# The last expert layer's results: rows added to an accumulator in DRAM by block, instead of gathered by token at the end

**Profiler page.** One profiled execution on the slowest core, in us unless ns is written; L12 is line 12 of the kernel. 1 busy time (PEld: TensorE's weight loads), 2 busy tenths in 40 slices (PEclk: granted clock), 3 DMA queues, 4 the chain that ended last, 5 costly groups with the idle time before them and its releaser, 6 DMA issues.

```text
span 1198.0 us, 18371 instructions
## 1 busy us (share of the span) xinstructions
PE 908.9 (76%) x5493; PEld 704.8 (59%) x5494; DVE 634.8 (53%) x1542; ACT 448.9 (37%) x940; POOL 547.7 (46%) x620
## 2 busy tenths in 40 slices
PE   3468888849879999999897028685868997899910
PEld 3357777746447777777675015362536785788810
DVE  6679999977634443323222344655643479333322
ACT  5559889934423333333233012123032331122200
POOL 7246656553135555555441775666301232433245
PEclk9789999979559999999989558787878999999965
DMA  8930000019115445444756733232102100222233
GB/s 248 210 80 2 0 0 0 1 62 385 60 40 154 145 144 151 143 145 149 241 114 146 273 98 114 70 121 74 48 0 69 55 1 1 79 89 89 76 94 129
DMA packets 65642, 122.88 MB, mean 103 GB/s; under 512 B 10176, under 2 KB 41408, under 8 KB 65440
## 3 DMA queue, kind: packets, MB, share of 16 engines
q1 hardware_dynamic: 48336, 74.84, 19.3%
q0 software_dynamic: 17232, 47.08, 14.9%
HBM read 80.59 MB, written 32.37 MB: 94 GB/s over the span
## 4 chain that ended last, share of the span: by engine, by line
PE 54%; DVE 20%; issue 7%; POOL 6%; DMA 5%; ACT 5%; SPq 2%; DVEq 0%; POOLq 0%; ACTq 0%
PE bank L885 13%; PE bank L1369 6%; PE bank L1890 4%; DVE ptl L610 4%; POOL yg L2081 3%; PE bank L864 3%; PE bank L1824 3%; PE bank L874 3%; PE bank L1390 3%; DVE rhid L1148 3%; PE bank L1872 3%; DVE nmax L602 2%; ACT rsil L988 2%; PE bank L1307 2%; PE bank L420 2%
## 5 line engine op out<-in xcount | busy, mean ns | idle before, releaser
L1220 POOL DMA_INDIRECT xg<-xn_rows,rowid x160 | 151.4, 946 | 173.4 <-PE bank L874 108.1
L885 PE MATMUL bank<-wres,xgt 128*128 x640 | 175.0, 397 | 9.2 <-DVE rhid L1148 3.7
L2081 POOL DMA_INDIRECT yg<-y_rows,slot x128 | 125.2, 978 | 74.0 <-issue 36.6
L885 PEld LDWEIGHTS bank<-wres,xgt 128*128 128x128 f32 x640 | 111.1, 193 | 49.0 <-issue 40.2
L1141 DVE COPY xgt<-bank 128x512 f32<-128x512 f32 x80 | 55.3, 692 | 147.3 <-PE bank L874 114.7
L538 ACT ACTIVATE prob<-bank,nmax 128x256 f32<-128x256 f32 x256 | 111.4, 510 | 7.7 <-DVE nmax L602 7.7
L420 PE MATMUL bank<-consts,prob 128*128 128x128 f32 x512 | 83.0, 286 | 35.3 <-DVE ptl L610 33.0
L602 DVE TENSOR_REDUCE nmax<-bank 128x2 f32<-128x512 f32 x128 | 87.8, 686 | 16.7 <-PE bank L407 16.2
L528 ACT ACTIVATE pth<-bank 128x512 f16<-128x512 f32 x128 | 80.0, 625 | 31.8 <-PE bank L420 31.5
L610 DVE TENSOR_TENSOR ptl<-bank,pth 128x512 f16<-128x512 f32 x128 | 87.3, 682 | 0.9 <-ACT pth L528 0.8
L906 PE MATMUL bank<-wres,rhidt 128*128 x320 | 83.3, 383 | 5.5 <-ACT rhidt L994 5.5
(11 more groups left out here) (261 smaller groups left out, 1967.4 us busy)
## 6 DMA issues: line engine op xcount, KB each, us to landing
y_rows<-yb SPq DMA_DIRECT2D x80, 256.0 KB, 2.8
kst<-khl SPq DMA_DIRECT2D x32, 224.0 KB, 5.4
wres<-in_w SPq DMA_DIRECT2D x2, 3072.0 KB, 17.4
wres<-in_w SPq DMA_DIRECT2D x1, 6144.0 KB, 34.6
wres<-in_w SPq DMA_DIRECT2D x4, 1536.0 KB, 14.4
y_rows<-yb SPq DMA_DIRECT2D x39, 128.0 KB, 2.1
xn_rows<-xn SPq DMA_DIRECT2D x8, 512.0 KB, 4.9
xg<-xn_rows,rowid POOLq DMA_INDIRECT x199, 3.0
```

The lines of the kernel that those rows point to most:

```text
L885: mm = pe.matmul(bank[2 + i % 2][:, s * DIM:(s + 1) * DIM], xgt0[:, i % 2, s, c, :], w[:, c], start=(c == 0), stop=(c == CH - 1), skip_gro ...
L1220: nc.gpsimd.indirect_dma_start(out=xg0[:, i % XG0, s, :], out_offset=None, in_=xn_rows0, in_offset=bass.IndirectOffsetOnAxis(ap=rowid0[:, ...
L2081: nc.gpsimd.indirect_dma_start(out=yg0[:, t % CG, k, :], out_offset=None, in_=y_rows0, in_offset=bass.IndirectOffsetOnAxis(ap=slot0[:, t, ...
```

**Timings so far.**

- median time: 1198.62 us
- time of the profiled execution: 1199.72 us
- its span: 1198.0 us
- TensorE busy: 908.9 us (76%)
- VectorE busy: 634.8 us (53%)
- GpSimd busy: 547.7 us (46%)
- the chain that ended last: PE 54%, DVE 20%, issue 7%, POOL 6%, DMA 5%
- granted TensorE clock, mean: 0.877

**Reference program.**

```python
def _L1_ffn_ref(x, gate_w, gate_bias, w1, w3, w2, sw1, sw3, sw2):   # xt: 2048 x 256
    scores = softmax(xt @ gate_w.T)
    _, idx = top_k(scores + gate_bias, 2)
    weights = take_along_axis(scores, idx, axis=1)
    y = zeros_like(xt)
    for e in range(8):
        gate_e = sum(where(idx == e, weights, 0.0), axis=1)
        h = silu(xt @ w1[e].T) * (xt @ w3[e].T)
        y = y + gate_e[:, None] * (h @ w2[e].T)
    z = silu(xt @ sw1.T) * (xt @ sw3.T) @ sw2.T          # the shared (dense) experts
    return y + z
x = x + tanh(g_ffn[1]) * _L1_ffn_ref(layernorm(x), ...)
```

**Patch.** A row of `xn_rows` now also holds the token's eight weights (0 where the expert isn't the token's), so the gather brings the weights along; rows are numbered from 1, row 0 is zero. VectorE takes a block's weight column by a small product and reduction, and multiplies the block's result by it as it leaves PSUM. `x` after the dense experts is stored to `acc_rows` in DRAM. GpSimd adds each block's 128 rows to `acc_rows` by an indirect DMA that adds; each adding DMA waits until the one before has landed, and rows that stand for no token go to 128 spare rows. The 39 stores to `y_rows`, the 32 gathers by token and the 32 multiply-adds are gone; at the end one DMA copies `acc_rows` to `out`, DRAM to DRAM. A gather of a block now waits for the copy of the block four before out of PSUM, not for its transposes.

```diff
+XROW = DIM + E1
-        xg = sb("xg", [P, XG, DIM], F32)
+        xg = sb("xg", [P, XG, XROW], F32)
             def rows():
-                nc.vector.tensor_copy(rowid[:, :], bank[3][:, 160:160 + BLOCKS1]).then_inc(r1["idx"], 1)
+                ids = bank[3][:, 160:160 + BLOCKS1]
+                link(nc.vector.tensor_scalar(spare[:, :], ids, 0.0, spare_row[:, 0:1], ALU.is_equal, ALU.mult))
+                nc.vector.tensor_tensor(addid[:, :], spare[:, :], ids, ALU.add)
+                nc.vector.tensor_copy(rowid[:, :], ids).then_inc(r1["idx"], 1)
             def rows_copy(j):
+                nc.vector.tensor_tensor_reduce(out=wprod[:, j % 4, :], in0=xg[:, j % XG, DIM:XROW], in1=expert_of[:, j, :],
+                                               scale=1.0, scalar=0.0, op0=ALU.mult, op1=ALU.add,
+                                               accum_out=wrow[:, j % 4:j % 4 + 1])
             def y_copy(j):
                 if j >= YS:
-                    dve.wait_ge(r1_yst[j % YS], 16 * (stored0(j % YS) + j // YS))
-                nc.vector.tensor_copy(yb[:, j % YS, :], bank[6 + j % 2][:, 0:DIM]).then_inc(r1["ys"], 1)
-            def combine(t0):
...
+                    dve.wait_ge(r1_add, 16 * (j - YS + 1))
+                nc.vector.tensor_scalar(yb[:, j % YS, :], bank[6 + j % 2][:, 0:DIM], wrow[:, j % 4:j % 4 + 1], None,
+                                        ALU.mult).then_inc(r1["ys"], 1)
         def moe1_pool(pool):
-            for j in range(BLOCKS1):
+            def gather(j):
                 if j >= XG:
-                    pool.wait_ge(r1["tr"], PAIRS0 + j - XG + 1)
+                    pool.wait_ge(r1["xt"], PAIRS0 + j - XG + 1)
                 nc.gpsimd.indirect_dma_start(
                     out=xg[:, j % XG, :], out_offset=None, in_=xn_rows,
                     in_offset=bass.IndirectOffsetOnAxis(ap=rowid[:, j:j + 1], axis=0)).then_inc(r1_xg[j % XG], 16)
-            for t in range(TILES):
-                for k in range(TOP1):
-                    nc.gpsimd.indirect_dma_start(
-                        out=yg[:, t % CG, k, :], out_offset=None, in_=y_rows,
...
+            def scatter_add(j):
+                pool.wait_ge(r1["ys"], PAIRS0 + j + 1)
+                if j:
+                    pool.wait_ge(r1_add, 16 * j)
+                else:
+                    pool.wait_ge(s_out, 16 * (BATCH + 1))
+                nc.gpsimd.indirect_dma_start(
+                    out=acc_rows, out_offset=bass.IndirectOffsetOnAxis(ap=addid[:, j:j + 1], axis=0),
+                    in_=yb[:, j % YS, :], in_offset=None, compute_op=ALU.add).then_inc(r1_add, 16)
+            for j in range(XG):
+                gather(j)
+            for j in range(XG, BLOCKS1 + XG + 2):
+                if j < BLOCKS1:
+                    gather(j)
+                if j >= XG + 2:
+                    scatter_add(j - XG - 2)
         def moe1_sync(sp):
-            for j in range(BLOCKS1):
-                sp.wait_ge(r1["ys"], PAIRS0 + j + 1)
-                sp.dma_start(y_rows[j * P:(j + 1) * P, :], yb[:, j % YS, :]).then_inc(r1_yst[j % YS], 16)
+            sp.wait_ge(m.rs, ROUTED1)
+            sp.dma_start(xn_rows[1:TOKENS + 1, DIM:XROW].rearrange("(p t) e -> p t e", t=TILES),
+                         selw[:, :, :]).then_inc(r1_xst, 16)
+            for b in range(BATCH):
+                sp.wait_ge(m.acc, Y1 + DENSE1 - BATCH + b + 1)
+                sp.dma_start(acc_rows[1:TOKENS + 1, :].rearrange("(p t) d -> p t d", t=TILES)[:, TPB * b:TPB * (b + 1), :],
+                             x[:, TPB * b:TPB * (b + 1), :]).then_inc(s_out, 16)
         # the end, on SyncE
-            for b in range(BATCH):
-                sp.wait_ge(r1["ca"], TILES + TPB * (b + 1))
-                sp.dma_start(out[:, b * TPB:(b + 1) * TPB, :], x[:, b * TPB:(b + 1) * TPB, :]).then_inc(s_out, 16)
+            sp.wait_ge(r1_add, 16 * BLOCKS1)
+            sp.dma_start(out, acc_rows[1:TOKENS + 1, :].rearrange("(p t) d -> p t d", t=TILES)).then_inc(s_out, 16)
```

More of the change, by code:

```diff
@@ L119, in gated_xattn_moe_kernel @@
         token = sb("token", [P, TILES], F32)
+        row_of = sb("row_of", [P, TILES], F32)
+        spare_row = sb("spare_row", [P, 1], F32)
+        zero_row = sb("zero_row", [1, XROW], F32)
         blockno = sb("blockno", [P, 2], F32)
@@ L214, in gated_xattn_moe_kernel @@
         row1 = sb("row1", [P, TILES, TOP1], F32, rt)
-        slot = sb("slot", [P, TILES, TOP1], U32, rt)
-        same = sb("same", [P, TILES, TOP1, E1], F32, rt)
-        wtop = sb("wtop", [P, TILES, TOP1], F32, rt)
+        expert_of = sb("expert_of", [P, BLOCKS1, E1], F32, rt)
+        wprod = sb("wprod", [P, 4, E1], F32, rt)
+        wrow = sb("wrow", [P, 4], F32, rt)
         rowhot = sb("rowhot", [P, TILES, TOP1, P], F16, rt)
@@ L223, in gated_xattn_moe_kernel @@
         rowid = sb("rowid", [P, BLOCKS1], U32, rt)
+        addid = sb("addid", [P, BLOCKS1], U32, rt)
+        spare = sb("spare", [P, BLOCKS1], F32, rt)
         yb = sb("yb", [P, YS, DIM], F32, rt)
-        yg = sb("yg", [P, CG, TOP1, DIM], F32, rt)
         wres = sb("wres", [P, U1 * E1, WCOLS], F32, rt)
@@ L323, in gated_xattn_moe_kernel @@
         STEPS0 = 53
+        ROUTED1 = STEPS0 + 12
         s_a1 = {n: sem("a1_" + n) for n in (
@@ L337, in gated_xattn_moe_kernel @@
         r1_xst = sem("r1_xn_stored")
+        r1_add = sem("r1_y_added")
         r1_xg = [sem(f"r1_rows_gathered{i}_") for i in range(XG)]
@@ L340, in gated_xattn_moe_kernel @@
         r1_yg = [sem(f"r1_y_gathered{i}_") for i in range(CG)]
-        xn_rows = nc.dram_tensor("xn_rows", [TOKENS, DIM], F32, kind="Internal").ap()
+        xn_rows = nc.dram_tensor("xn_rows", [TOKENS + 1, XROW], F32, kind="Internal").ap()
         xn_rows0 = nc.dram_tensor("xn_rows0", [TOKENS, DIM], F32, kind="Internal").ap()
         y_rows0 = nc.dram_tensor("y_rows0", [BLOCKS0 * P, DIM], F32, kind="Internal").ap()
-        y_rows = nc.dram_tensor("y_rows", [BLOCKS1 * P, DIM], F32, kind="Internal").ap()
+        acc_rows = nc.dram_tensor("acc_rows", [TOKENS + 1 + P, DIM], F32, kind="Internal").ap()
         block = ctx.enter_context(nc.Block())
@@ L781, in constants_pool @@
                            allow_small_or_imprecise_dtypes=True).then_inc(s_made, 1)
+            nc.gpsimd.iota(row_of[:, :], [[1, TILES]], base=1, channel_multiplier=TILES,
+                           allow_small_or_imprecise_dtypes=True).then_inc(s_made, 1)
+            nc.gpsimd.iota(spare_row[:, :], [[1, 1]], base=TOKENS + 1, channel_multiplier=1,
+                           allow_small_or_imprecise_dtypes=True).then_inc(s_made, 1)
+            nc.gpsimd.memset(zero_row[:, :], 0.0).then_inc(s_made, 1)
             nc.gpsimd.iota(blockno[:, :], [[P, 2]], base=0, channel_multiplier=1,
@@ L785, in constants_pool @@
                            allow_small_or_imprecise_dtypes=True).then_inc(s_made, 1)
-            nc.gpsimd.wait_ge(s_made, 6)
+            nc.gpsimd.wait_ge(s_made, 9)
             nc.gpsimd.tensor_copy(countk[:, :, :], count[:, :].unsqueeze(2).broadcast_to([P, BLOCKS0, TOP0])).then_inc(s_made, 1)
@@ L1156, in moe0_vector @@
             weights()
-            dve.wait_ge(s_made, 5)
+            dve.wait_ge(s_made, 8)
             starts()
@@ L1161, in moe0_vector @@
             experts()
-            dve.wait_ge(s_made, 7)
+            dve.wait_ge(s_made, 10)
             for t in range(TILES):
@@ L1329, in ranks @@
                 pe.wait_ge(r1["mask"], 2)
-                pe.wait_ge(s_made, 7)
+                pe.wait_ge(s_made, 10)
                 o = bank[3]
@@ L1549, in split @@
                 mine = top[:, :, 0:TOP1]
-                link(nc.vector.tensor_scalar(slot[:, :, :], mine, -1.0, None, ALU.add))
                 link(nc.vector.tensor_scalar(blk[:, :, :], mine, 1.0 / P, -1.0 / P - 0.5 + 1.0 / (2 * P), ALU.mult, ALU.add))
@@ L1559, in hot @@
                         nc.vector.tensor_scalar(rowhot[:, t, k, :], count[:, 1:P + 1], row1[:, t, k:k + 1],
-                                                token[:, t:t + 1], ALU.is_equal, ALU.mult)
+                                                row_of[:, t:t + 1], ALU.is_equal, ALU.mult)
                         op = nc.vector.tensor_scalar(blkhot[:, t, k, 0:BLOCKS1], count[:, 0:BLOCKS1], blk[:, t, k:k + 1], None,
@@ L1570, in experts @@
                                         ALU.mult).then_inc(r1["exp"], 1)
[L1572 to L1578, removed]
+                link(nc.vector.tensor_tensor(expert_of[:, :, :], count[:, 0:E1].unsqueeze(1).broadcast_to([P, BLOCKS1, E1]),
+                                             expf[:, :].unsqueeze(2).broadcast_to([P, BLOCKS1, E1]), ALU.is_equal))
             def rows():
                 dve.wait_ge(r1["ids"], TILES + 1)
-                nc.vector.tensor_copy(rowid[:, :], bank[3][:, 160:160 + BLOCKS1]).then_inc(r1["idx"], 1)
+                ids = bank[3][:, 160:160 + BLOCKS1]
```

(52 more changed lines are left out.)

**Outcome.** The kernel now needs 1.3% more time.

The changed kernel takes 1217.56 us in the median (10 runs, 1213.91 to 1224.54); the kernel before takes 1202.19 us in the runs made beside it. The ratio is 1.013, with a 95% interval of 1.0102 to 1.0158: slower by 1.3%, clear of the noise. The profiled execution has a span of 1216.6 us, 18.6 more than that of the kernel before.

The account below looks back on a forecast made before the run. The prediction took the serial adds to bound the blocks' stage: first add at 1030.7 us, 39 x 4.2 = 164 brings 1195, and final copy (13) plus program end (2) give 1210 us, range 1165 to 1250.

Parts of the forecast that it names:

- the 53 us tail of gathers by token: After the blocks' stage: gathers, multiply-adds and stores with TensorE idle, 1144.76 to 1198.0 us, which the change removes.
- a chain of their own: Blocks' stage: 39 adds, each waiting for the previous landing, pace it at 4.2 us a block against TensorE's 3.03.
- the price of one add: Blocks' stage: an add's issue to landing, bounded between 2.8 us (gather) and 4.9 (gather then store), middle 3.85.
- The forecast's other outcome: Blocks' stage: add costs no more than a gather, 3.1 us a block, 1167 us; faster by over 1% given 0.36.
- the wake of GpSimd: Blocks' stage, between an add's landing and the next add: 0.3 to 0.4 us, GpSimd's usual gap.
- A second term: Kernel's end: 2048 KB DRAM-to-DRAM copy, about 12 us scaled from weight loads, 13 with the fixed part, plus 2 to the end.
- the 1209.5 us of the sum: Whole kernel: first add at about 1030.7, 39 x 4.2 = 164 brings 1195, then copy and end, given as 1210 us.
- more buffers do not loosen the chain: Blocks' stage: gathers queue behind the adds, so TensorE is held to the adds' pace whatever the buffers.

**Why the forecast of 1210 us came out low, in the right direction.**

The forecast said: TensorE paces the blocks before; the change removes the 53 us tail of gathers by token; but the adds, each waiting for the one before, form a chain of their own that is slower than TensorE, so the time ends near 1210 us, slower being the likeliest outcome. The direction and the mechanism were right. The kernel takes 1217.56 us against 1202.19, a ratio of 1.013.

**The main cause is the serial wait between adding DMAs, times the price of one add.** An add takes 3.8 us from its start to its landing, and the next one starts nearly 0.8 us after that: 4.58 us a block for 39 blocks, where TensorE needed 3.03 before. That adds 59.5 us to the stage; the shorter tail gives back 40.9. With the odd blocks added to a second accumulator (its sum into the output left out), so that two adds may be in flight, the pace was 3.10 us and the kernel took 1160.32 us, with the same number and length of add instructions. The Trainium skill, in "DMA: Bandwidth & Descriptors", section "Rules for kernel authors", says that an accumulating DMA reads its destination and writes it later, so that another write in between is lost, and asks to wait for the earlier DMA's semaphore; the kernel's wait follows that rule, and no run here takes it away on one accumulator.

**The price of one add was well guessed, in part by luck.** The forecast put issue to landing between a gather (2.8 us) and a gather followed by a store (4.9), and took the middle, 3.85; it measured 3.8. Nothing but the bounds spoke for the middle, and the parts were not as thought: with the same DMA writing instead of adding (so that nothing is summed), landing came after 2.4 us and the time was 1168.45 us, so the addition itself costs 1.4 us, of which 0.6 lie in GpSimd's instruction (1.59 against 0.99 us). The forecast's other outcome, 1167 us if an add cost no more than a gather, fell with that price. The same page of the Trainium skill, section "Anatomy of one DMA", gives 2.0 us plus bytes / 436e3 for a DMA issued by GpSimd, which makes an estimate of 2.3 us for 128 KB. The plain write at 2.4 agrees; the gathers at 2.9 lie 0.6 above it, and the add at 3.8 lies 1.5 above it, so the formula does not price an adding DMA.

**The step that failed is the wake of GpSimd**, the time from an add's landing until GpSimd starts the next one. The forecast took 0.3 to 0.4 us for it, the usual gap between two of GpSimd's DMA instructions, and so 4.2 us a block. It measured 0.77, because two waits stand directly before each add, and the one for the landing is then an instruction of its own (which of the two matters, no run separates): with the wait for the block's result moved ahead of the gather before, the next add started 0.27 us after the landing and the adds in the middle of the stage were 4.01 us apart. The usual gap (0.30 us) was the wrong row to take, as no wait is still open in it. The trace of the kernel before had the right one, behind the last store, where several waits stand before the first gather by token (start, duration in us, what):

```profile
1144.76 1.68 DMA y_rows<-yb
...
1146.47 0.04 POOLq L1675
1146.51 0.70 issue
1147.21 0.95 POOL yg L1680
```

The store lands at 1146.44 and the gather starts 0.77 us later. In the changed kernel the adds' stage took 177.6 us (1030.3 to 1207.9) where 39 x 4.2 = 163.8 was forecast, 13.8 us more: the gaps were 15.7 us longer than 39 x 0.35, the landings 2.0 us shorter than 39 x 3.85.

**A second term was off the other way.** The final copy was put at 13 us plus 2 to the end, scaled from the weight loads (3072 KB in 17.4 us) with a fixed part that no row gave; the copy of 2048 KB from DRAM to DRAM took 8.2 us, and the span ended 8.7 us after the last add had landed. That gave back 6.3 us. The two errors, +13.8 and -6.3, with 0.4 us of an earlier first add, make the 7.1 us between the 1209.5 us of the sum and the span of 1216.6; that they partly cancel is luck. The time forecast stood just within 1% of the kernel before; the measured one is 1.3% off.

**What seemed a cause and wasn't.** The profile names VectorE's copy of a block's result as what released 32 of the 39 adds. With six result buffers instead of three the copy left the chain, and the pace was 4.67 us and the time 1220.91: copy and add were only released by the same landing. So the forecast was right that more buffers do not loosen the chain.

Left open: what makes an add 0.8 us dearer than a write behind GpSimd's instruction; why TensorE's mean granted clock differed (0.881 to 0.890) between the five runs of the kernel with one wait before the add, which took 1200.06 to 1214.33 us; and why the DRAM-to-DRAM copy moves its bytes faster than the weight loads did.

**What to carry to other kernels.**

Where DMAs must wait for one another, the pace is issue to landing plus the issuing engine's start after its wait, times their number, however idle the DMA engines are (0.36 here); compare that with the pace of the stage that is to hide them before counting the tail that goes. Splitting the target so that two may be in flight gives far more (4.58 to 3.10 us a block, before the cost of summing the two targets, which no run here has) than more buffers (nothing) or one wait fewer before the DMA (4.58 to 4.20). For the engine's start, take a row behind as many waits as will stand there, not a gap without a wait. When the profile names a releaser that ends just before the instruction starts, look whether both hang on an earlier event.

**What the runs showed of the hardware that was not expected.**

- An indirect DMA of 128 rows of 1 KB into DRAM took 2.4 us from issue to landing as a write and 3.8 (3.6 to 4.1) as an add; GpSimd was busy with the instruction for 0.99 and 1.59 us, and its queue, gathers included, carried 3744 and 7488 packets for the same bytes.
- GpSimd's adding DMA started 0.27 us after the landing that it waited for when that was the only wait before it, and 0.77 us after it when there were two.
- One DMA of 2048 KB from DRAM to DRAM landed 8.2 us after its issue, 250 KB a microsecond (7.9 to 8.4 us in the experiments), against 177 for the weight loads (3072 KB in 17.4 us).
